# A recurrent scan with its decay shared between VectorE and GpSimd, scores that stream their keys three times, and transposes one tile ahead

### What is the reference?

```python
def step(S, xs):
    r_t, w_t, k_t, v_t, a_t, b_t = xs
    sa = jnp.einsum('bhij,bhj->bhi', S, a_t)
    S = S * jnp.exp(w_t)[:, :, None, :] + sa[..., None] * b_t[:, :, None, :] + v_t[..., None] * k_t[:, :, None, :]
    o_t = jnp.einsum('bhij,bhj->bhi', S, r_t)
    return (S, o_t)
...
return o_flat * g @ W_o
...
scores = jnp.einsum('bhqd,bhkd->bhqk', q, k) / jnp.sqrt(jnp.asarray(D, x.dtype))
topv = jax.lax.top_k(scores, k_keep)[0]
```

### What was edited?

Of the decayed state VectorE makes the first head's 256 elements and GpSimd the second's, with a semaphore of its own on which TensorE waits as well. GpSimd makes its half of step t + 1 at the start of its turn for step t, ahead of the product with `r` and of the key-value product. The scores' matmuls read the 38 keys three times over, so that each streams 114 columns and writes 114 columns of PSUM, of which the first 38 are kept or are overwritten by the next tile's. Behind the scan the transposes of tile j + 1 are issued ahead of the projection of tile j.

```diff
+        half_ready = sem("half_ready")
...
             def scan_decayed(t):
                 pe.wait_ge(dec_ready, t + 1)
+                pe.wait_ge(half_ready, t + 1)
                 mm(ps(x_bank(t), 0, ST), ident[:], decayed[t % 2], start=False, stop=True).then_inc(x_mm, 1)
...
-            def attn_out(j):
+            def turn_y(j):
                 pe.wait_ge(y_ready, j + 1)
                 if j >= 2:
                     pe.wait_ge(yT_ready, j - 1)
...
                 ins.then_inc(yT_mm, 1)
+
+            def attn_out(j):
                 pe.wait_ge(yT_ready, j + 1)
...
-            for j in range(NT):
+            turn_y(0)
+            for j in range(NT):
+                if j + 1 < NT:
+                    turn_y(j + 1)
                 attn_out(j)
...
-                        ins = mm(ps(s, tile * T, (tile + 1) * T), qm[:, s, at:at + P],
-                                 kT[:, half * B * T + n * T:half * B * T + (n + 1) * T],
+                        keys = kT[:, half * B * T + n * T:half * B * T + (n + 1) * T]
+                        ins = mm(ps(s, tile * T, (tile + 3) * T), qm[:, s, at:at + P],
+                                 keys.unsqueeze(1).broadcast_to([P, 3, T]),
                                  start=(i == 0), stop=(i == len(parts) - 1))
...
-                    v.tensor_tensor(s4(decayed[t % 2]), s4(before), along_i(awb(t, PW)), ALU.mult)\
+                    v.tensor_tensor(s4(decayed[t % 2])[:, 0], s4(before)[:, 0],
+                                    awb(t, PW)[:, 0].unsqueeze(1).broadcast_to([P, HD, HD]), ALU.mult)\
                         .then_inc(dec_ready, 1)
...
+            def scan_half(t):
+                pool.wait_ge(s_ready, t + 1)
+                g.tensor_tensor(s4(decayed[t % 2])[:, 1], s4(state[(t + 1) % 2])[:, 1],
+                                tcol(t, PW)[:, 1].unsqueeze(1).broadcast_to([P, HD, HD]), ALU.mult)\
+                    .then_inc(half_ready, 1)
+
             def scan(j):

                 for t in range(j * TPT, min(T, (j + 1) * TPT)):
                     n = t // GT
+                    if t + 1 < T:
+                        scan_half(t + 1)
...
             scan_kv(0)
+            scan_half(0)
             scan_kv(1)
```

### What did one profiled run look like?

The page is one execution under the profiler, slowest core; times in us unless marked ns, Lnnn a source line. Parts: engine busy times, 40 slices in busy tenths (PEclk is TensorE's granted clock), DMA queues, the critical chain, the costliest instruction groups (busy, mean ns, idle before and its releaser), DMA issues. The chain is left out here.

```text
span 534.4 us, 7323 instructions
## 1 busy us (share of the span) xinstructions
PE 464.3 (87%) x2348; PEld 334.5 (63%) x2348; DVE 328.2 (61%) x1178; ACT 133.5 (25%) x356; POOL 177.9 (33%) x206
## 2 busy tenths in 40 slices
PE   3989979989789985899979889995898999999995
PEld 2654545556354563454856778884555678989884
DVE  1569999999999999572571599997241411010102
ACT  1440322313112132453014333332104112121220
POOL 0355766667676673100222243441010200000003
PEclk9999999999999997699988755555556899999999
DMA  8954503021050016600049101100000023999003
GB/s 304 388 105 163 172 1 118 2 89 50 0 144 0 1 27 249 232 2 0 1 127 366 59 9 11 11 10 9 2 0 1 29 64 111 307 316 319 25 20 102
DMA packets 44209, 52.69 MB, mean 99 GB/s; under 512 B 19175, under 2 KB 37201, under 8 KB 43180
## 3 DMA queue, kind: packets, MB, share of 16 engines
q1 hardware_dynamic: 41228, 48.53, 28.5%
q10 hardware_dynamic: 2464, 2.39, 1.4%
q0 software_dynamic: 480, 1.31, 0.8%
HBM read 44.42 MB, written 9.90 MB: 102 GB/s over the span
## 5 line engine op out<-in xcount | busy, mean ns | idle before, releaser
L543 PE MATMUL psum<-r 128*128 128x80 f32 (+2 forms) x432 | 69.7, 319 | 0.7 <-ACT r L1167 0.7
L1859 POOL TENSOR_TENSOR sr<-r 128x512 f32<-128x512 f32 x38 | 48.8, 1283 | 53.1 <-DVE r L1474 53.1
L543 PEld LDWEIGHTS psum<-r 128*128 128x128 f32 (+1 forms) x432 | 57.0, 182 | 7.9 <-ACT r L1167 1.1
L670 PE MATMUL psum<-r,ident 128*128 128x512 f32 x76 | 42.6, 643 | 16.2 <-DVE r L1461 16.1
L1749 DVE TENSOR_TENSOR r<-r,psum 128x320 f32<-128x320 f32 x16 | 7.8, 488 | 76.8 <-ACT r L1265 76.8
L683 PEld LDWEIGHTS psum<-sr,ident 128*128 128x128 f32 x320 | 40.1, 191 | 8.5 <-issue 7.0
L666 PE MATMUL psum<-r,ident 128*128 128x512 f32 x76 | 43.2, 651 | 1.3 <-POOL r L1845 1.2
L841 PE MATMUL psum<-r 128*128 128x38 f32 x192 | 39.9, 385 | 3.7 <-POOL r L1898 2.9
L683 PE MATMUL psum<-sr,ident 128*128 128x128 f32 (+1 forms) x320 | 42.4, 278 | 0.7 <-POOL sr L1859 0.7
L841 PEld LDWEIGHTS psum<-r 128*128 128x128 f32 x192 | 37.9, 299 | 6.3 <-POOL r L1898 4.9
L1845 POOL TENSOR_TENSOR r<-r 128x512 f32<-128x512 f32 x38 | 40.3, 1062 | 0.3 <-DMA r<-r 0.3
(11 more groups left out here) (247 smaller groups left out, 844.5 us busy)
## 6 DMA issues: line engine op xcount, KB each, us to landing
r<-in_gate_up SPq DMA_DIRECT2D x8, 1024.0 KB, 6.2
r<-in_down SPq DMA_DIRECT2D x12, 512.0 KB, 8.7
packed_dram<-r SPq DMA_DIRECT2D x4, 768.0 KB, 3.2
r<-packed_dram SPq DMA_DIRECT2D x3, 768.0 KB, 4.9
xs_dram<-in_zero SPq DMA_DIRECT2D x16, 128.0 KB, 3.1
w1t<-in_gate_up SPq DMA_DIRECT2D x2, 1024.0 KB, 7.1
sr<-in_down SPq DMA_DIRECT2D x4, 512.0 KB, 9.3
w2t<-in_gate_up SPq DMA_DIRECT2D x2, 1024.0 KB, 8.7
```

What stands on the lines that cost most here:

```text
L543: ins = mm(dst, lhs(k), rhs(k), start=(k == 0), stop=(k == chunks - 1))
L670: mm(ps(x_bank(t), 0, ST), ident[:], decayed[t % 2], start=False, stop=True).then_inc(x_mm, 1)
L1859: g.tensor_tensor(dst, s4(state[t % 2]), along_i(tcol(t, PR)), ALU.mult).then_inc(sr_ready, 1)
```

### What were the times without the change?

| | |
|---|---|
| time, median of 3 runs | 537.97 us (535.58 to 538.01) |
| the profiled execution: its time, its span | 536.27 us, 534.4 us |
| mean granted TensorE clock | 0.869 |
| TensorE busy with matmuls | 464.3 us (87%) |
| VectorE busy | 328.2 us (61%) |
| GpSimd busy | 177.9 us (33%) |
| scan: first and last product with `r` start at | 41.7 us, 193.6 us |

### What happened to the run time?

The kernel now needs 0.68% more time.

| | before | after |
|---|---|---|
| time, median | 537.05 us (535.58 to 538.04, 6 runs) | 540.2 us (539.41 to 542.54, 6 runs) |
| ratio of the times, 95% interval | | 1.0068 (1.004 to 1.0097) |
| the profiled execution: its span | 534.4 us | 538.1 us |
| scan: first and last state addition start at | 40.9 us, 192.8 us | 40.4 us, 201.5 us |
| last state addition's end to the first matmul of the feed-forward layer | 29.1 us | 27.2 us |

The change made the kernel slower by 0.68%. By the traces the scan ends 8.8 us later (202.2 against 193.4 us); the stretch behind it gives back 1.9 us and the attention 3.1 us, and the rest is unchanged within 0.1 us: 3.7 us on the span.

A forecast was written before the change was run, and what follows sets the result against it. VectorE was taken to set the scan's pace. 2 us net from the scan, 1 to 2 us from transposes, and an even chance of a higher attention clock (about 523 us with, 534 without) gave 529 us, between 517 and 540.

The forecast's parts named there:

- the net of the scan: Scan: VectorE saves 0.26 us a step, 10 us over 38 steps; the later key-value product eats most, leaving 2 us net.
- The later key-value product: Scan: GpSimd's key-value product comes about 0.6 us later, TensorE waits in order, its matmuls slide into the next step's decayed matmul.
- rival at 544 us: GpSimd's later product and side work become the scan's loop, 0.2 us a step more; clock stays low; slower given 0.16.
- The sizes of the two halves: Scan, decayed state: VectorE's half takes 0.42 us, saving 0.26 us a step; GpSimd's half takes 0.55 to 0.73 us.
- GpSimd has the time free: Scan: GpSimd has about 2 us free a step, so its sum fits with the half added.
- The transposes one tile ahead: Behind the scan: transposes moved ahead of the projections gain 1 to 2 us.
- The clock in the attention: Longer score streams may hold the upper clock: output projections' 16 us shrink by nearly 8, later layers some 4; one in two.

### Why was the prediction wrong?

Forecast was a faster kernel, 529 us between 517 and 540; it took 540.2 us, 0.68% more than before. The step that failed is the net of the scan: 10 us of VectorE's work saved, about 8 us of it lost to a later key-value product, 2 us gained, and nothing set down for a longer time of VectorE's other operations. The scan got 9.2 us longer (161.8 us for 152.6), and those other operations took 14.3 us more.

**The main cause.** The forecast counted each of VectorE's other operations at its old length. They are not independent of GpSimd: VectorE's side work in the scan (mixing tokens, ternary weights) reads two tensors from SBUF, or one at a faster pace (a weight's 128x512 elements scaled and compared in 0.49 us at the shortest, where the scan's operations of that size take 0.68), and it stretches while GpSimd reads SBUF. Before the change GpSimd's key-value product ended just ahead of the side work (in one step at 113.02 us, the side work starting at 113.21). With 0.73 us of half a decayed state put ahead of it, it ends in the middle of the side work (in a step of the changed kernel at 108.45 us, the side work having started at 107.74). The mixing operation went from a mean of 377 to 611 ns, and all that lengthened cost VectorE 14.3 us, against the 9.8 us that the half saved. With the whole decayed state back on VectorE and the rest of the change kept, the kernel took 532.67 us. Two runs on top of that show the cause: an extra GpSimd multiplication for which nothing waits, put behind the key-value product and so beside the side work, cost 7.2 us (539.9 us); two memsets of 0.86 us together, at the same place, cost nothing (530.96 us), and the mixing then took 345 ns.

The Trainium skill has the rule, in SBUF — State Buffer, section "SBUF: two separate sides": VectorE and GpSimd share a pair of ports as an exclusive lock, held for a whole instruction, which a VectorE operation takes in a mode that uses two ports or with two SBUF inputs, the latter only against a GpSimd operation that reads SBUF. The trace agrees: the scan's own operations, with one operand in PSUM, kept 680 and 687 ns, and a 128x256 operation with both operands in SBUF went from 418 to 982 ns. It was not held up for its whole length: in the step of the changed kernel told above it ended at 108.72 us, 0.27 us behind GpSimd's product, though alone it takes 0.42.

**It could be read before.** Two timeline lines of the kernel before, the same pair of operations in two steps:

```profile
108.83 0.61 DVE L1371 SCALAR_TENSOR_TENSOR r<-r,pvec,xnT 128x128 f32<-128x128 f32 x2
...
112.98 0.73 POOL L1789 TENSOR_TENSOR r<-r 128x256 f32<-128x256 f32 x1
...
113.21 0.91 DVE L1371 SCALAR_TENSOR_TENSOR r<-r,pvec,xnT 128x128 f32<-128x128 f32 x2
```

Where GpSimd is idle the pair takes 0.61 us, where GpSimd's side operation runs beside it 0.91. The forecast used the GpSimd line as a price for the half and did not look at what VectorE did beside it.

**The later key-value product** was forecast, and it came: TensorE waited 17.9 us for it. It was the smaller part, and smaller than the 8 us set aside for it. With the key-value product moved ahead of GpSimd's product with `r`, TensorE's wait for it was gone, VectorE's idle time in the scan fell from 8.8 to 4.1 us, and the scan got 4.0 us shorter; it was still 5.2 us longer than before the change, all of it VectorE's busy time. The forecast's rival at 544 us said that GpSimd's later product and side work become the loop of the scan, at 0.2 us a step more, and that the clock in the attention stays low. It had the sign and the smaller cause. That its price is near the 0.24 us a step measured is luck: GpSimd did not become the loop, as it still waited 31.7 us of the scan for VectorE's state, and the clock in the middle of the attention rose.

**The sizes of the two halves** were right: 0.266 us saved on VectorE for 0.26 forecast, 0.73 us on GpSimd for 0.55 to 0.73. That GpSimd has the time free was right too, though not at the 2 us a step that were read from one step: its waits for VectorE's state add up to 51.1 us over 37 steps, 1.4 us each. It was beside the point: with the memsets GpSimd was as busy as in the changed kernel, and the kernel was faster.

**The transposes one tile ahead** were put at 1 to 2 us. From the last state addition to the feed-forward layer the trace has 27.2 us for 29.1, and it has 27.2 us too in the kernel with this part alone. The time of that kernel, 536.78 us, can't be told from that of before, so the gain is shown by traces alone.

**The clock in the attention** was put at one chance in two for about 12 us, mostly in the output projections. It rose, but not there. These are the windows of the changed kernel in the middle of the attention and over the projections (length, then PE, PEld, DVE, ACT and POOL busy us with counts, granted clock, DMA share, GB/s), which stood at 0.55 and 0.50 before:

```profile
302.00:335.00 33.00, 24.14 (x179) 21.52 (x179) 29.35 (x256) 12.71 (x51) 13.40 (x21) 0.76 0.15 29
...
380.00:396.00 16.00, 13.90 (x45) 8.29 (x43) 5.66 (x17) 1.91 (x4) 1.87 (x3) 0.50 0.00 1
```

In the middle VectorE sets the pace, and a faster TensorE moved nothing: from VectorE's first mask to the last division the traces have 76.8 us before (300.8 to 377.6) and 76.7 us after (304.6 to 381.3). The output projections are still at 1.2 GHz. The gain is 3.1 us at one place, ahead of that mask: the value projection behind the first scores, where the granted clock between 290 and 302 us was 1.00 for 0.72 before, and whose matmuls went from a median of 634 to 379 ns while VectorE waited for the scores that queue behind them. That wait, in brackets, before and after:

```profile
300.81 0.36 DVE L1625 TENSOR_TENSOR r<-r,cthr 128x190 f32<-128x190 f32 x1 [5.22 <-ACT r L1189]
...
304.59 0.36 DVE L1634 TENSOR_TENSOR r<-r,cthr 128x190 f32<-128x190 f32 x1 [2.03 <-ACT r L1197]
```

With the scores back at 38 columns the value projection has 634 ns again. So the step was wrong in place and in size: 3 us instead of 12. Why the output projections stay at the lower clock is open.

### What carries over to other kernels?

Work moved from VectorE to GpSimd is not priced by GpSimd's free time but by what VectorE runs while GpSimd reads: in these traces operations with a PSUM operand kept their length, and those with two SBUF tensors and the fast single-input ones got longer. Before such a move, look in the timeline for one VectorE instruction of the same shape with two lengths, and at what GpSimd does beside the longer one. An order of work on an engine that looks like slack may be what keeps two engines apart: ahead of a loop's side work, 0.73 us more on GpSimd cost more than the 0.27 us that it saved.

### What did the hardware show beyond that?

Adding 32 us of memsets to GpSimd in the scan made the scan 2.7 us shorter (152.5 to 149.8 us), and VectorE's mixing then took 345 ns in place of 377. A likely reason, read from single steps and not tested alone: GpSimd's own side multiplications come later and meet less of VectorE's side work. One of them started at 113.07 us, where the mixing pair beside it, 0.61 us long, ended; in the kernel before its like started at 112.98, 0.23 us ahead of a pair of 0.91 us. The stretching goes both ways: a GpSimd addition of 128x256 elements took 764 ns on average before the change and 926 after it. And TensorE stayed at 1.2 GHz (granted clock 0.50) through 16 us of output projection in which its matmuls were busy 15.5 us in the kernel before, with longer scores ahead of them or without.
